# Another order of steps for a three-part decoder layer: later steps of a batch nearer together, power operations singly, routed heads of the last three batches at smaller distances

**Profile.** The page is one execution under the profiler, slowest core; times in us unless marked ns, Lnnn a source line. Parts: engine busy times, 40 slices in busy tenths (PEclk is TensorE's granted clock), DMA queues, the critical chain, the costliest instruction groups (busy, mean ns, idle before and its releaser), DMA issues.

```text
span 1480.0 us, 28555 instructions
## 1 busy us (share of the span) xinstructions
PE 1310.6 (89%) x8960; PEld 984.6 (67%) x8960; DVE 865.3 (58%) x2800; ACT 742.2 (50%) x2168; POOL 576.1 (39%) x921
## 2 busy tenths in 40 slices
PE   1898999998999989898998989899899989996765
PEld 0666767676777767676776767677676767665533
DVE  2434445657666665657666565756666575755653
ACT  2454545554645555454555545455555546463321
POOL 1434353435353533435344343534344343523200
PEclk9999999999999999999999999999999999998955
DMA  6000011010101011010101011010101101010110
GB/s 225 8 8 8 15 38 28 26 40 14 55 12 49 25 38 30 23 51 14 49 17 47 23 30 42 14 50 17 50 25 39 30 21 46 14 42 17 44 46 15
DMA packets 42151, 51.32 MB, mean 35 GB/s; under 512 B 8595, under 2 KB 29203, under 8 KB 41747
## 3 DMA queue, kind: packets, MB, share of 16 engines
q1 hardware_dynamic: 42004, 49.50, 12.0%
HBM read 19.83 MB, written 4.19 MB: 16 GB/s over the span
## 4 chain that ended last, share of the span: by engine, by line
PE 72%; DVE 12%; POOL 6%; issue 4%; ACT 2%; DMA 0%; DVEq 0%; ACTq 0%; SPq 0%; POOLq 0%
PE bank L535 18%; PE bank L510 9%; PE y_bank L585 5%; PE bank L518 5%; PE bank L677 5%; PE bank L573 4%; PE bank L562 4%; PE bank L544 4%; PE bank L554 3%; PE bank L502 3%; PE bank L552 3%; PE bank L650 2%; POOL q_inv L488 2%; POOL probs L472 2%; PE bank L609 2%
## 5 line engine op out<-in xcount | busy, mean ns | idle before, releaser
L465 POOL TENSOR_TENSOR qk_rot<-qk_rot,rope_sin 128x512 f32<-128x512 f32 x128 | 163.6, 1278 | 479.4 <-DVE rope_sin L874 477.5
L472 POOL TENSOR_SCALAR probs<-probs,row_inv 128x128 f32<-128x128 f32 (+1 forms) x512 | 214.1, 439 | 196.8 <-DVE row_inv L890 195.2
L735 ACT ACTIVATE probs<-scores,neg_max 128x128 f32<-128x128 f32 (+1 forms) x512 | 225.8, 448 | 75.0 <-DVE neg_max L882 75.0
L793 ACT ACTIVATE m_probs<-bank 128x512 f32<-128x512 f32 x256 | 139.0, 596 | 212.7 <-PE bank L665 212.7
L882 DVE CUSTOM_DVE_ANT_0 scores<-bank,mask_s 128x128 f32<-128x128 f32 (+1 forms) x512 | 152.0, 352 | 120.7 <-PE bank L554 120.7
L746 ACT ACTIVATE probs_t<-bank 128x384 f32<-128x384 f32 x256 | 114.9, 494 | 107.5 <-PE bank L562 107.1
L898 DVE TENSOR_REDUCE m_max<-bank 128x2 f32<-128x512 f32 x256 | 164.1, 682 | 5.2 <-PE bank L650 5.0
L562 PE MATMUL bank<-ident,probs 128*128 128x128 f32 x768 | 113.5, 278 | 43.6 <-POOL probs L472 43.6
L535 PE MATMUL bank<-wqkv_high,x_t_high 128*128 128x512 f32 x384 | 140.6, 448 | 4.7 <-DVE h_rows L916 3.2
L488 POOL TENSOR_TENSOR q_inv<-q_ss,power 128x4 f32<-128x4 f32 x128 | 126.8, 1010 | 38.3 <-DVE q_ss L988 38.3
L585 PE MATMUL y_bank<-wout_s,o_t 128*128 128x256 f32 x512 | 135.0, 387 | 0.0
(11 more groups left out here) (147 smaller groups left out, 2374.3 us busy)
## 6 DMA issues: line engine op xcount, KB each, us to landing
fk_parts<-fk_high SPq DMA_DIRECT2D x128, 64.0 KB, 2.1
fq_parts<-fq_high SPq DMA_DIRECT2D x128, 64.0 KB, 2.1
x_in<-in_x SPq DMA_DIRECT2D x16, 256.0 KB, 2.7
z<-in_x SPq DMA_DIRECT2D x16, 256.0 KB, 2.7
c_in<-in_ctx_in SPq DMA_DIRECT2D x16, 256.0 KB, 2.7
fk_parts<-fk_low SPq DMA_DIRECT2D x64, 64.0 KB, 2.1
fq_parts<-fq_low SPq DMA_DIRECT2D x64, 64.0 KB, 2.1
out<-z SPq DMA_DIRECT2D x16, 256.0 KB, 2.1
```

Of the source, the lines that this page charges most:

```text
L465: nc.gpsimd.tensor_tensor(tile, tile, rope_sin[n % 2][:, :], ALU.add).then_inc(rot_done, 1)
L472: ins = nc.gpsimd.tensor_scalar(tile, tile, row_inv[:, n % STAT_SLOTS, t:t + 1], 1.0, ALU.mult, ALU.mult)
L735: ins = nc.scalar.activation(probs[:, n % P_SLOTS, lo:hi], scores[:, n % S_SLOTS, lo:hi], ACT.Exp, bias=neg_max[:, at, t:t + 1], scale=-1. ...
L793: nc.scalar.activation(m_probs[:, n % MP_SLOTS, :], ring.bank("m_again", b, m)[:, :], ACT.Exp)\
```

**Starting point.**

| what | value |
|---|---|
| time, median of 3 runs | 1479.32 us (1476.2 to 1480.14) |
| profiled execution: its own time, its span | 1481.75 us, 1480.0 us |
| mean granted PE clock | 0.956 of full speed |
| PE busy | 1310.6 us (89%) |
| DVE busy | 865.3 us (58%) |
| ACT busy | 742.2 us (50%) |
| POOL busy | 576.1 us (39%) |
| chain that ended last | PE 72%, DVE 12%, POOL 6%, issue 4%, ACT 2% |

**Reference program.**

```python
x = layernorm(x + local_attention(x, W_qkv, W_out))      # 16 heads of 64, windows of 128, rotary
x = layernorm(x + cross_attention(x, ctx, Wq, bq, Wk, bk, Wv, bv))   # one head of 256
x = layernorm(x + routed(x, ...))
# routed: 16 heads of 16
q_norm   = q / norm(q)                                    # per row and head
q_scaled = (q_norm + query_embedding) * softplus(temperature)
h        = softmax(q_scaled @ k.T / 4) @ v
gates    = softmax(h @ Wr.T + br); keep the top 3, times 3
sw       = softmax(h @ Ws.T + bs)
out      = (h * sum of the masked gates) @ Wp.T + bp
```

**Change tried.** Only `program_order` changes. The sort key becomes one number, ten times the tick plus the place. Cross attention and the first routed steps get other places, from half a tick to two ticks earlier; each of the eight power steps gets a place of its own, 2.4 places apart, in place of groups of two, four and two; `z2`, `sum3` and `m_turn` stand earlier within their ticks. The steps of the routed heads go through a helper `heads` with a start and a spacing: two ticks earlier than before at the old spacing for most batches, at 0.75 of the spacing for the third last batch and at half for the last two.

```diff
     def put(tick, place, name, b, i=0):
-        at.append((tick, place, len(at), (name, b, i)))
+        at.append((10 * tick + place, len(at), (name, b, i)))
...
         put(t + 9, 3.4, "z1", b)
-        put(t + 10, 1.0, "norm1", b)
-        put(t + 10, 5.5, "x1T", b)
-        put(t + 10, 9.0, "xq", b)
-        put(t + 11, 9.0, "cross_scores", b)
-        put(t + 11, 9.5, "cross_norm", b)
-        put(t + 12, 9.0, "cross_turn", b)
-        put(t + 13, 4.5, "cross_values", b)
-        put(t + 13, 9.0, "z2", b)
-        put(t + 14, 1.0, "norm2", b)
-        put(t + 14, 5.5, "x2T", b)
-        put(t + 14, 9.0, "fq", b)
-        put(t + 15, 9.0, "fk", b)
-        put(t + 15, 9.5, "squares", b)
+        put(t + 10, 0.5, "norm1", b)
+        put(t + 10, 3.2, "x1T", b)
+        put(t + 10, 7.5, "xq", b)
+        put(t + 11, 2.9, "cross_scores", b)
+        put(t + 11, 5.2, "cross_norm", b)
+        put(t + 12, 0.4, "cross_turn", b)
+        put(t + 12, 5.0, "cross_values", b)
+        put(t + 12, 6.4, "z2", b)
+        put(t + 13, 1.0, "norm2", b)
+        put(t + 13, 5.5, "x2T", b)
+        put(t + 13, 9.0, "fq", b)
+        put(t + 14, 1.4, "squares", b)
         for i in range(POW_STEPS):
-            put(t + 15 + (i + 2) // 4, 9.8, "power", b, i)
-        put(t + 16, 9.0, "fv", b)
-        put(t + 18, 1.0, "scaled", b)
-        put(t + 18, 9.0, "fqT", b)
+            put(t + 14 + i // 4, 2.3 + 2.4 * (i % 4), "power", b, i)
+        put(t + 14, 5.0, "fk", b)
+        put(t + 14, 9.0, "fv", b)
+        put(t + 16, 0.6, "scaled", b)
+        put(t + 16, 5.5, "fqT", b)
+
+        first, half = {B - 3: (18.5, 0.75), B - 2: (17.5, 0.5), B - 1: (17.3, 0.5)}.get(b, (18, 1.0))
+        first += t
+
+        def heads(at, place, name, i):
+            put(first + at * half, place * half, name, b, i)
+
         for i in range(QUADS):
-            put(t + 17 + 2 * i, 0.5, "stack_k", b, i)
-            put(t + max(19, 17 + 2 * i), 0.5, "stack_q", b, i)
-            put(t + 21 + 2 * i, 9.6, "m_turn", b, i)
-            put(t + 24 + 2 * i, 7.5, "m_values", b, i)
-            put(t + 25 + 2 * i, 0.7, "m_back", b, i)
-        for h in range(HALVES):
-            put(t + 20 + h, 2.1, "m_scores", b, h)
-            put(t + 23 + h, 2.2, "m_again", b, h)
-            put(t + 23 + h, 3.2, "m_exp", b, h)
-            put(t + 20 + h, 3.3, "m_max", b, h)
-        put(t + 23, 2.0, "v_copy", b)
-        put(t + 32, 0.8, "hT", b)
-        put(t + 32, 5.5, "gate", b)
-        put(t + 32, 9.7, "factor", b)
-        put(t + 33, 5.5, "ffn", b)
-        put(t + 33, 9.7, "sum3", b)
-        put(t + 34, 1.0, "norm3", b)
-    return [step for _, _, _, step in sorted(at)]
+            heads(2 * i - 3, 0.5, "stack_k", i)
+            put(max(t + 16.7, first + (2 * i - 3) * half), 0.5, "stack_q", b, i)
+            heads(2 * i + 1, 6.6, "m_turn", i)
+            heads(2 * i + 4, 7.5, "m_values", i)
+            heads(2 * i + 5, 0.7, "m_back", i)
+        for k in range(HALVES):
+            heads(k, 2.1, "m_scores", k)
+            heads(k, 3.3, "m_max", k)
+            heads(k + 3, 2.2, "m_again", k)
+            heads(k + 3, 3.2, "m_exp", k)
+        heads(3, 2.0, "v_copy", 0)
+        heads(12, 0.8, "hT", 0)
+        heads(12, 5.5, "gate", 0)
+        heads(12, 9.7, "factor", 0)
+        heads(13, 5.5, "ffn", 0)
+        heads(13, 7.0, "sum3", 0)
+        heads(14, 1.0, "norm3", 0)
+    return [step for _, _, step in sorted(at)]
```

**Predicted.** The prediction took PE to bound the kernel, though with gaps; 1479 us less 42 us for the batches and 12 us for the end gave 1425 us. It predicted 1427 us, between 1395 and 1460.

**Effect.** Change in run time: +9.3%.

The changed kernel takes 1615.8 us (median of 4 runs, 1614.8 to 1616.11) where the kernel before takes 1477.76 us (4 runs beside them): a ratio of 1.093, 95% interval 1.0905 to 1.0958. It is 138 us slower.

A forecast was written before the change was run, and what follows sets the result against it.

The forecast's parts named there:

- a stall of PE once per batch: Mid-run, PE idles 3 to 4.7 us per batch while `scaled` awaits powers behind `sum3`; saving 3 us over 14 batches, 42 us.
- single power operations: On POOL, powers issued one by one hold the scaling of probabilities for 1 us at a time, not 4.
- 12 us at the end: Last batches: half the routed heads of the batch before the last move ahead of `fqT`, into idle PE, saving 12 us.
- the conversion of places in the order into time: Between `sum3` and `scaled`: 3.6 places instead of 1.3, at about 1.04 us a place, give 2.4 us more room.
- fewer falls of the granted clock: Around the stall in each batch, some 1 to 2 us more are lost where the clock falls.
- The prediction's own way to the other side: PE waits in order for unfinished norms, cross scores and maxima, 4 us per batch above savings: 1500 us; slower had 0.07.

**Why the prediction was wrong.**

The prediction was 1427 us, between 1395 and 1460; measured were 1615.8 us, against 1477.8 us before. It had three terms: a stall of PE once per batch, behind the power operations on POOL, that the change would shorten by 3 us (42 us in all), single power operations that would hold POOL for less long (within the same 3 us), and 12 us at the end.

**The step that failed is the conversion of places in the order into time**, and with it the 42 us. The prediction took a place as 1.04 us, found 3.6 places instead of 1.3 between `sum3` and `scaled`, and read 2.4 us more room from that. A place has no length of its own: the room is the work that an engine finds between the two steps. In the new order DVE finds one rotation there, 1.25 us long, and on POOL a rotation of 1.27 us now stands between the inverse deviation of `sum3` and the last two powers. In the tenth batch before, DVE waited 1.22 us for the inverse deviation in `norm3` and 1.15 us for the powers in `scaled`:

```profile
784.52 0.74 DVE L835 TENSOR_SCALAR z<-z,moments,rstd 128x256 f32<-128x256 f32 x2 [1.22 <-POOL rstd L455]
786.40 0.69 DVE L993 TENSOR_TENSOR fq<-fq,q_inv 128x512 f32<-128x512 f32 x1 [1.15 <-POOL q_inv L488]
```

After, `norm3` stands behind `scaled`, and the one wait is longer than the two:

```profile
833.63 0.69 DVE L1001 TENSOR_TENSOR fq<-fq,q_inv 128x512 f32<-128x512 f32 x1 [3.60 <-POOL q_inv L496]
```

Over the whole run these two waits of DVE grew from 45.3 to 57.6 us in sum, and PE's wait for a bank that a mask behind them still reads from 30.0 to 43.0 us. And the sum had no term at all for PE work that the same edit moves from one part of the batch to another, which is where most of the time went.

**The main cause of the measured outcome is the distribution of PE work over the eight ticks of a batch**, a tick being the stretch from the scores of one pair of heads to those of the next. A tick lasts as long as PE's work in it, or as the loop of the local attention through DVE, ACT and POOL, whichever is longer. The new places took `gate`, `fv` and `ffn`, 4.3 us of PE work, out of the first three ticks of a batch, which PE's waits for the other engines set, and put them into the last five, in which PE had no idle time before. In the tenth batch the first three ticks together last 37.2 us (37.1 before) in spite of the lighter load; the last five went from 48.3 to 57.2 us, 5.4 us of it more busy time of PE and 3.5 us idle PE. The batch went from 85.4 to 94.4 us.

That most of this is the balance and not the nearness of dependent steps is shown from both sides. Moving only two projections of 1.73 us out of the full seventh tick into the first two, with the distances from `norm1` to `fqT` as changed, brought the kernel from 1615.8 to 1549.8 us. Moving only two projections into the seventh tick, in the kernel before, where they met no unfinished step, made that kernel 4.3% slower (1545.0 against 1478.1 us). With the short distances kept, the routed heads two ticks later again and `fk` and `fv` back, so that the first ticks are filled as before, the kernel took 1513.4 us, and a batch 85.3 us on average (84.5 before the change, 93.5 after it). That run also moved `sum3` away from `scaled`, but placing `scaled` behind the masks, which takes the same hold away, was worth only 18 us. The first and the third of these times are of one run each. By them 66 us of the 138 at least, and up to 102, hang on where the PE steps stand.

The distances alone, without the single powers and the tail, took 1605.3 us, so they carry 129 of the 138 us.

**The stall that the prediction aimed at is there and can be shortened**, as it read from the profile: in the run with the first ticks filled again, the first three ticks, among them the one with the stall, fell from 36.2 to 33.1 us together, on average over ten batches. That is the 3 us forecast. But the fourth tick took it back (9.5 to 13.1 us): 1.2 us are more PE work, the rest is idle PE, where DVE waits 3.1 us for the cross scores before it can mask. What this wait costs the whole kernel was not tried alone.

**The clock was counted on the wrong side.** The prediction expected fewer falls of the granted clock. In the tenth batch after the change, the first three ticks run at 0.77, 0.93 and 0.91, where before one tick ran at 0.88 and the rest at 1.00. PE's busy time grew by 51 us for the same matmuls, while the span grew by 134 us. How much of the 51 us would have been waiting at full clock, since the lower clock falls on ticks in which PE waits anyway, was not separated.

**Single power operations and the end** brought nothing. The two together, on the kernel before, cost 0.8% (1488.8 against 1476.3 us). Of the 12 us forecast at the end 2.4 came (143.9 to 141.5 us after the last scores), and the distances alone have an end of 137.7 us: with the spacing of the last batches halved, PE waits for the row maxima just ahead of it (16.4 us of such waits at the end of the kernel with the single powers and the smaller spacing alone, 6.6 us before), and once 8.0 us for something that the profile does not name.

The prediction's own way to the other side named steps that meet others unfinished, with 4 us per batch and 1500 us. The sign was that of the result; the mechanism was the smaller part (the fourth tick), and the batch lost 9 us, not 4.

**What to carry to other kernels.**

Where all engines walk through one fixed order, cut the trace at the start of the repeated loop and compare, for each turn of it, the matrix work placed in it with the loop's own latency. Here 1.73 us of work taken out of turns near that latency shortened them by only 0.62 and 0.07 us, and 3.46 us moved into a full turn added all of itself. Before shortening distances between dependent steps, count the work per turn modulo the period, since a shift by some ticks in one batch meets another batch's steps. Places in an order are not times.

**What the runs showed of the hardware.**

The share of PE's busy time hid a slower clock: the same 8,960 matmuls were busy for 51.2 us longer. In the tenth batch after the change the granted clock is at its full level (2.4 GHz) while PE idles in the first tick, and it averages 0.77 over that tick because it drops to the lower level (1.2 GHz) only after the idle stretch, when the work is back:

```profile
831.00:837.00 6.00, 2.67 (x22) 1.88 (x18) 3.30 (x10) 1.09 (x2) 2.60 (x3) 1.00 0.00 0
840.00:845.00 5.00, 4.04 (x18) 3.02 (x15) 1.08 (x4) 1.96 (x4) 2.90 (x5) 0.50 0.27 67
```

In the first row PE works 2.67 of 6 us at full clock; in the second, after that, 4.04 of 5 us at half of it. The Trainium skill, page "Perfetto Trace Analysis", section "Optimization Strategy", says that consistent bubbles can mean that there isn't enough SBUF or PSUM for the next tile. The bubbles here repeat in each batch, and one of them is a wait for a bank, 3.4 us in the tenth batch; but with the same buffers and banks, moving steps in the order alone took back 102 of the 138 us.
